# Vision tower on eight cores: second channel's G products ahead of the third Haar product, mixed products ahead of the third G, and products ordered by tile shape

**Profiler page.** One profiled execution on the slowest core, in us unless ns is written; L12 is line 12 of the kernel. 1 busy time (PEld: TensorE's weight loads), 2 busy tenths in 40 slices (PEclk: granted clock), 3 DMA queues, 4 the chain that ended last, 5 costly groups with the idle time before them and its releaser, 6 DMA issues.

```text
span 76.3 us, 1430 instructions; the slowest of 8 cores (75.9 to 76.3 us)
## 1 busy us (share of the span) xinstructions
PE 69.4 (91%) x540; PEld 51.8 (68%) x540; DVE 39.2 (51%) x146; ACT 28.3 (37%) x65; POOL 12.5 (16%) x34
## 2 busy tenths in 40 slices
PE   3989989999898999999996899998979999999970
PEld 3845757798567879797875645686458943887740
DVE  1032120998909758594982689853953740440230
ACT  1602224333345065010265727776146894200000
POOL 6519068700050230000000000000600000000000
DMA  0998899999999979997999961000000000002001
GB/s 0 230 147 222 273 289 341 288 284 227 275 251 225 209 170 242 225 215 152 273 442 386 350 262 41 0 0 0 9 0 0 0 0 0 0 0 58 2 0 61
DMA packets 3772, 11.73 MB, mean 154 GB/s; under 512 B 669, under 2 KB 2709, under 8 KB 3541
## 3 DMA queue, kind: packets, MB, share of 16 engines
q1 hardware_dynamic: 3478, 11.53, 56.7%
q10 hardware_dynamic: 288, 0.12, 0.8%
HBM read 11.44 MB, written 0.22 MB: 153 GB/s over the span
## 4 chain that ended last, share of the span: by engine, by line
PE 69%; DVE 9%; DMA 9%; ACT 5%; issue 2%; SPq 2%; DVEq 0%
PE PSUM L385 62%; DMA W1K<-w1k 9%; PE PSUM L586 2%; PE PSUM L601 2%; DVE ST L963 2%; ACT L787 2%; DVE BD L1027 2%; PE PSUM L687 2%; SPq L356 1%; SPq L355 1%; DVE SD L865 1%; DVE H L1055 1%; ACT X2T L845 1%; ACT KT L795 1%; DVE MV L967 1%
## 5 line engine op out<-in xcount | busy, mean ns | idle before, releaser
L385 PE MATMUL PSUM<-WARM 128*128 128x256 f32 x38 | 11.3, 443 | 1.2 <-DVE WARM L860 1.2
L385 PEld LDWEIGHTS PSUM<-WARM 128*128 128x128 f32 x38 | 8.3, 226 | 3.5 <-DVE WARM L860 1.2
L385 PE MATMUL PSUM<-LINED,DG 128*128 128x144 f32 (+2 forms) x60 | 9.1, 303 | 0.3 <-DVE LINED L937 0.3
L385 PEld LDWEIGHTS PSUM<-LINED,DG 128*128 128x128 f32 x60 | 8.4, 189 | 0.9 <-issue 0.9
L385 PE MATMUL PSUM<-X,WE 128*128 128x196 f32 (+1 forms) x48 | 6.9, 335 | 0.0
L1157 POOL TENSOR_SCALAR_AFFINE_SELECT DG<-V 128x1024 f32<-128x1024 f32 x4 | 4.4, 1092 | 14.8 <-DVE TL L905 5.6
L385 PEld LDWEIGHTS PSUM<-X,WE 128*128 128x128 f32 (+1 forms) x48 | 5.6, 163 | 1.3 <-issue 0.8
L1202 POOL TENSOR_TENSOR H2B<-H,BC 128x192 f32<-128x192 f32 x2 | 1.2, 586 | 26.8 <-DVE H L1055 26.8
L865 DVE TENSOR_TENSOR SD<-W1K 128x192 f32<-128x192 f32 x6 | 1.9, 354 | 7.0 <-DMA W1K<-w1k 7.0
L877 DVE SCALAR_TENSOR_TENSOR OLG<-LINED,V,OLG 128x196 f32<-128x196 f32 (+2 forms) x8 | 3.2, 405 | 3.5 <-ACT LINED L737 3.5
L385 PE MATMUL PSUM<-X2T,MW 96*128 96x180 f32 x24 | 4.2, 321 | 0.5 <-ACT X2T L845 0.5
(11 more groups left out here) (159 smaller groups left out, 113.7 us busy)
## 6 DMA issues: line engine op xcount, KB each, us to landing
A<-a SPq DMA_DIRECT2D x2, 2880.0 KB, 33.5
MW<-mw SPq DMA_DIRECT2D x2, 576.0 KB, 19.8
PW<-pww SPq DMA_DIRECT2D x2, 448.0 KB, 9.2
X<-x SPq DMA_DIRECT2D x3, 196.0 KB, 5.4
W1K<-w1k SPq DMA_DIRECT2D x3, 192.0 KB, 5.4
WE<-plw SPq DMA_DIRECT2D x3, 192.0 KB, 7.6
BC<-bcw SPq DMA_DIRECT2D x1, 384.0 KB, 11.0
WQK<-wqk SPq DMA_DIRECT2D x1, 288.0 KB, 11.9
```

Source lines behind the costliest of these rows:

```text
L385: return nc.tensor.matmul(out, lhsT, rhs, start=start, stop=stop)
```

**Timings so far.**

| what | before |
|---|---|
| time, median of 3 runs | 78.02 us (77.92 to 78.33) |
| profiled execution: time / span of the slowest core | 78.12 us / 76.3 us |
| spans of the eight cores | 75.9 to 76.3 us |
| TensorE busy | 69.4 us (91%) |
| VectorE busy | 39.2 us (51%) |
| ScalarE busy | 28.3 us (37%) |
| mean granted TensorE clock | 0.998 to 1.0 on every core |
| chain that ended last: TensorE / VectorE / DMA / ScalarE | 69% / 9% / 9% / 5% |
| products on `WARM` | 38 instructions, 11.3 us busy |

**Computes.**

```python
# patch embedding, two branches
loc = conv(x, pl_w, pl_b, stride=16)                      # local branch
loc = dwconv(gelu(loc), pl_dw, pl_pw, pl_pwb)             # 3x3 depthwise, then 1x1
g = wavelet_packet(x)                                     # 4 levels of Haar
g = gelu(conv(g, pg_w1, pg_b1))
g = gelu(dwconv(g, pg_dw, pg_pw, pg_pwb))
glob = conv(g, pg_w2, pg_b2)
gate = 0.5 * (tanh(alpha) + 1)
h = (1 - gate) * loc + gate * glob
h = relu(dwconv(h, f1...)); h = relu(dwconv(h, f2...)); h = dwconv(loc + h, f3...)
t = layernorm(tokens of h) * ln_g + ln_b                  # + class tokens
# attention: 12 heads of 16, keys used as values, softmax over keys, out projection, residual
# feed-forward: patches gelu(t @ W1 + b1) @ W2 + b2; six class tokens through pairs of
# five experts, of which a softmax gate keeps one; result added to the residual
```

**Patch.** Eight edits. In the embedding G 1 moves ahead of Haar 2 and mixed 0 ahead of G 2. The bias product reads a stationary operand of all 128 rows, of which only the first holds ones, where it had one row of ones. The local and w2 products swap the order of their A and P parts, with the readers on ScalarE and VectorE swapped likewise. The key transposes do both large ones ahead of both small ones. The class products take 96 stationary columns instead of 32, so the class rows lie 64 partitions further down. The third expert product goes ahead of the first transposes of the hidden rows.

```diff
             keep_clock(1, 7)
             embed_g(0)
+            embed_g(1)
             haar(2)
-            embed_g(1)
+            embed_mixed(0)
             embed_g(2).then_inc(emb_done, 1)
-            embed_mixed(0)
             embed_mixed(1)
...
+        FIRST_ROW = CST[:, 0:1].to_broadcast([128, 128])
...
-                    mm(t3[l - 1], ONES[0:1, :], BF3[0:1, :], True, False)
+                    mm(t3[l - 1], FIRST_ROW, BF3, True, False)
...
             def loc_from_a():
                 wa, _ = weights("loc")
-                mm(in_halves(PSUM[:, LOC_BANKS[0], 0:CA]), wa[:, 0:DA], padded(TL[:, :]), False, True).then_inc(loc_done, 1)
                 for j in range(2):
                     last = mm(PSUM[DB * j:DB * (j + 1), LOC_BANKS[1], 0:CP], wa[:, DA:D], half_of(TL[:, :], j), False, True)
                 last.then_inc(loc_done, 1)
+                mm(in_halves(PSUM[:, LOC_BANKS[0], 0:CA]), wa[:, 0:DA], padded(TL[:, :]), False, True).then_inc(loc_done, 1)
...
             pe.wait_ge(g2_ready, 2)
+            p_from_p("w2", W2_BANKS, G2P[:, :], False).then_inc(w2_done, 1)
             a_from_p("w2", W2_BANKS, G2P[:, :], False).then_inc(w2_done, 1)
-            p_from_p("w2", W2_BANKS, G2P[:, :], False).then_inc(w2_done, 1)
...
             def transpose_keys(n):
-                for i in range(NP):
-                    for k, parts in enumerate((DA, DB)):
+                for k, parts in enumerate((DA, DB)):
+                    for i in range(NP):
...
-            out_cls_rows = PSUM[0:CT, CLS_BANK, 0:D]
+            def class_product(column, rhs, start, stop):
+
+                return mm(PSUM[0:3 * CT, CLS_BANK, 0:D], CST[:, column - 2 * CT:column + CT], rhs, start, stop)
+
             for u in range(NU):
                 pe.wait_ge(h2_ready, u + 1)
-                mm(out_cls_rows, CST[:, C_CLS + u * CT:C_CLS + (u + 1) * CT], H2[:, tile_rows(u)], u == 0, False)
+                class_product(C_CLS + u * CT, H2[:, tile_rows(u)], u == 0, False)
...
             expert_hidden(1, [(a, HH, HH) for a in range(NQ)])
+            pe.wait_ge(hid_ready, 4)
+            expert_hidden(2, [(NQ, HQ * q, HQ) for q in range(NQ)])
             pe.wait_ge(hid_ready, HC)
             transpose_hidden(0, CPH * [128])
-            expert_hidden(2, [(NQ, HQ * q, HQ) for q in range(NQ)])
             transpose_hidden(1, CPH * [128])
...
-            mm(out_cls_rows, CST[:, C_SUM:C_SUM + CT], EU[:, :], False, True).then_inc(sum_done, 1)
+            class_product(C_SUM, EU[:, :], False, True).then_inc(sum_done, 1)
...
-            for j, (dst, n) in enumerate(((LMA, CA), (LMP, CP))):
-                act.wait_ge(loc_done, j + 1)
+            for n_done, (j, dst, n) in enumerate(((1, LMP, CP), (0, LMA, CA))):
+                act.wait_ge(loc_done, n_done + 1)
...
             dve.wait_ge(w2_done, 1)
             dve.wait_ge(lm_ready, 1)
+            nc.vector.scalar_tensor_tensor(out=CURP[0][:, :], in0=PSUM[:, W2_BANKS[1], 0:CP], scalar=TH[:, 3:4], in1=LMP[:, :],
+                                           op0=ALU.mult, op1=ALU.add).then_inc(curp_ready[0], 1)
+            dve.wait_ge(w2_done, 2)
+            dve.wait_ge(lm_ready, 2)
             nc.vector.scalar_tensor_tensor(out=padded(CURA[0][:, :]), in0=two_banks(W2_BANKS[0]), scalar=TH[:, 2:3], in1=in_halves(LMA[:, :]),
                                            op0=ALU.mult, op1=ALU.add).then_inc(cura_ready[0], 1)
-            dve.wait_ge(w2_done, 2)
-            dve.wait_ge(lm_ready, 2)
-            nc.vector.scalar_tensor_tensor(out=CURP[0][:, :], in0=PSUM[:, W2_BANKS[1], 0:CP], scalar=TH[:, 3:4], in1=LMP[:, :],
-                                           op0=ALU.mult, op1=ALU.add).then_inc(curp_ready[0], 1)
...
-            nc.vector.tensor_copy(YC[:, :], PSUM[0:NCT, CLS_BANK, 0:D]).then_inc(yc_ready, 1)
+            nc.vector.tensor_copy(YC[2 * CT:2 * CT + NCT, :], PSUM[2 * CT:2 * CT + NCT, CLS_BANK, 0:D]).then_inc(yc_ready, 1)
```

More of the change, by code:

```diff
@@ L110, in vit_tower @@
         WARM = sb("WARM", 256)
-        ONES = sb("ONES", 128)
         LINED = sb("LINED", 6 * 2 * (CP + LINE))
@@ L146, in vit_tower @@
         HX = sb("HX", NEXP * HC * CT)[:, :].rearrange("p (c t) -> p c t", t=CT)
-        GB, EU, YC = sb("GB", D), sb("EU", D), sb("YC", D, NCT)
+        GB, EU, YC = sb("GB", D), sb("EU", D), sb("YC", D)
         ST, MV, RS = sb("ST", 3 * NU * 6), sb("MV", 3 * NU * 2), sb("RS", 3 * NU)
@@ L376, in _ @@
             sp.wait_ge(yc_ready, 1)
-            sp.dma_start(out_cls, YC[:, :]).then_inc(cls_stored, 16)
+            sp.dma_start(out_cls, YC[2 * CT:2 * CT + NCT, :]).then_inc(cls_stored, 16)
             sp.wait_ge(main_stored, 16 * NU)
@@ L511, in _ @@
             pe.wait_ge(g2_ready, 2)
+            p_from_p("w2", W2_BANKS, G2P[:, :], False).then_inc(w2_done, 1)
             a_from_p("w2", W2_BANKS, G2P[:, :], False).then_inc(w2_done, 1)
-            p_from_p("w2", W2_BANKS, G2P[:, :], False).then_inc(w2_done, 1)
             t3 = [PSUM[:, T3_BANK[u], 0:D] for u in range(NU)]
             pe.wait_ge(ld_bc, 16)
+            pe.wait_ge(ld_cst, 16)
             pe.wait_ge(pads, 1)
@@ L1162, in _ @@
             gp.memset(KV[:, :, :, :], 0.0).then_inc(kv_ones, 1)
-            gp.memset(ONES[:, :], 1.0)
             gp.memset(P[:, :, :, S:ROWS], 0.0)
```

**Outcome.** Change in run time: -1.0%.

| | before | after |
|---|---|---|
| time, median of 5 runs | 78.16 us (77.92 to 78.33) | 77.51 us (76.98 to 78.47) |
| ratio to before, 95% interval | 1 | 0.9895 [0.9851, 0.9939] |
| profiled execution: time / span of the slowest core | 78.12 / 76.3 us | 77.08 / 75.4 us |
| spans of the eight cores | 75.9 to 76.3 us | 74.7 to 75.4 us |
| TensorE busy | 69.4 us (91%) | 66.6 us (88%) |

What follows compares the result with a forecast made beforehand. From 10 us to the end TensorE was taken as the bound, at full granted clock. Terms of 0.2 + 0.2 + 0.15 + 0.1 + 0.1 = 0.75 us off 78.02 us gave 77.3 us, range 76.8 to 77.9 us.

Steps and rivals of the forecast that it cites:

- The embedding: New product order in the embedding: third Haar product and third G about 0.2 us later, VectorE's 0.34 us wait mostly eaten; counted as nothing.
- The risk seen beforehand: Embedding: weight of the first mixed products lands at 11.5 us, third G 0.6 us later; part of the slower way to 78.4 us.
- Third expert product: Expert products: it occupies 0.79 us where four rounds of 0.16 us are 0.64 us, so 0.15 us goes.
- Key transposes: Key transposes: two shape changes fewer per call, but ScalarE waited only 0.20 us for the second call; 0.2 us saved.
- Bias products: One-row bias product, standing twice: in and out of its shape costs 0.2 us, about 0.1 us each goes; 0.2 us saved.
- Products of w2: The w2 products: 0.1 us saved, estimated by the same change of tile shape.
- Class products: Last class product saves 0.1 us; those ahead of the second norm give nothing, as VectorE's norm ends that stretch.
- The feared case: Bias and class products: wider stationary operands save nothing; part of the strongest way to slower, 78.4 us (chance of slower 0.08).

**Why the prediction was right, and where its terms were off.**

The forecast was 77.3 us (76.8 to 77.9 us), 0.75 us less than before, with a new order of the embedding that gives nothing and reordered products that give everything. The mechanism was right; two of its terms were too small, one came by another way, and one reached the end only in part. Measured: 77.51 us, ratio 0.9895 [0.9851, 0.9939], 0.82 us less.

**The main cause is the order of the products by tile shape, behind the embedding.** From the first depthwise product of f1 to the copy of the class rows, every core took 50.59 to 50.61 us before and 49.67 to 49.70 us after: 0.92 us less. With the embedding in its old order and all other edits kept this stretch took 49.66 to 49.69 us and the kernel 0.9881 [0.9770, 0.9992] of the time before. A product of 192 columns takes 0.32 us, and each change between 128*128 and 64*128 or 1*128 adds 0.20 us; leaving 128*64 adds 0.15 us and leaving 128*32 adds 0.12 us. Several small products in a row pay once. The Trainium skill, page "TensorEngine Tiling (Array Packing)", section Key Properties, says that changing the tiling mode drains TensorE. The row of products in alternating shapes agrees: its weight loads pause for 0.22 to 0.30 us at each change, and a change costs 0.12 to 0.20 us.

**The embedding, forecast as nothing: nothing was found.** With that order alone the ratio was 1.0005 [0.9942, 1.0068], and in the changed kernel f1 started at 23.18 us on the median core where it had started at 23.22 us. The reasoning held, with a size off: the third Haar product came 0.34 us later on the median core (forecast 0.2 us) and the G activation 0.43 us later (forecast about 0.2 us). On the slowest core the third G starts 1.55 us behind the third Haar product in both kernels (11.66 - 10.11 and 12.00 - 10.45), since the first mixed products took the place that the second G had: it is late by what the Haar product is late. The risk seen beforehand, that the mixed products wait for their weight, came true on two of the eight cores of the changed kernel's trace: there the weight loads paused for 1.11 and 0.97 us ahead of them, on the other six for 0.55 or 0.56 us, whether or not the trace names the weight. The local activation came 0.23 us earlier, but VectorE, still busy with G's taps, began the local ones at 17.27 us in both kernels. The 0.34 us for which VectorE had waited absorbed it. The new order also works against the rest of the change: it splits the mixed products in two, with two more changes of shape. Their weight loads stood in one block for 14.66 - 12.52 = 2.14 us before and stand in two for (12.00 - 11.19) + (14.34 - 12.86) = 2.29 us.

**Third expert product, forecast 0.15 us: 0.28 us.** The step that failed is the size of the term. It counted only the excess inside the expert block, 0.79 us against four rounds of 0.16 us, and left out the second change, which lengthens the transposes: six of them take 0.71 us in one piece and 0.47 + 0.39 = 0.86 us around the expert product. With this product alone put back, the part from the first expert product to the first down product took 4.38 us instead of 4.09 us, and the whole stretch 0.28 us more.

**Key transposes, forecast 0.2 us: 0.17 us, and for the reason given.** TensorE became 0.29 us faster in the first call and the two calls save 0.57 us, but ahead of the second one's copy ScalarE had waited only 0.20 us. With the old order alone put back the stretch grew by 0.17 us. The rest became a wait of TensorE's weight loads for ScalarE behind the transposes, 0.73 us in the changed kernel where they wait 0.34 us with the old order.

**Bias products, forecast 0.2 us: 0.26 us.** The forecast took 0.2 us for the way in and out of the one-row shape and booked half of it for each product. The 0.20 us are the way out alone. The way in costs the same in both kernels, as the last products ahead of the bias (`p_from_a`) are of 128*64 and are left for another shape in any case. The weight loads on `TAPA`, four of 128*128 and four of 128*64, start at 26.43 us before and at 26.19 us after, and the bias product follows 0.94 us behind in both (at 27.37 and 27.13 us). So two changes went, worth 0.4 us, and not all of it reached the end: the depthwise product behind began only 0.09 us sooner after its bias product. In the changed kernel's second case VectorE ended that product's input at 31.27 + 0.42 = 31.69 us and the weight loads follow at 31.81 us. With the one-row form alone put back the stretch grew by 0.26 us, of which two steps of 0.09 us are these starts; where the other 0.08 us comes from was not isolated.

**Products of w2, forecast 0.1 us by a saved change of shape: 0.10 us, by another way.** Between the first w2 product and the f1 depthwise product nothing was gained (2.93 us before and after, on the slowest cores), since VectorE now makes the 64-channel part first and TensorE waits 0.63 us for the other. The gain is behind it. Before, VectorE's taps on the 64-channel part ended at 25.76 us and held up the products that read them, which started at 25.81 us; after, the taps end at 25.19 us and TensorE goes from depthwise to these products 0.10 us sooner (25.81 - 23.38 = 2.43 us before, 25.57 - 23.24 = 2.33 us after). That this term came out at its size is luck. This reading is from the two traces; the edit was not run alone.

**Class products, forecast 0.1 us at the end and nothing ahead of the second norm: about 0.05 us at the end.** From the first down product to the class copy it takes 73.97 - 65.94 = 8.03 us before and 72.92 - 64.94 = 7.98 us after, on the slowest cores. The copy now starts right behind VectorE's last addition to the rows, which ends at 72.53 + 0.36 = 72.89 us, so more could not reach the end. From the `KV` products of attention to the experts, with the class products of the second norm between, the traces show another 0.04 us less (61.56 - 49.96 = 11.60 us and 60.85 - 49.29 = 11.56 us). Neither was run alone. The feared case, that the wider stationary operand saves nothing, did not come: 128*96 beside 128*128 costs nothing.

The term of the expert product was too small by 0.13 us and that of the bias products by 0.06 us. The five sizes read, 0.26 + 0.17 + 0.28 + 0.10 + 0.05 us, and the 0.04 us from the second norm make 0.90 us of the 0.92 us. The whole gain by the traces, 0.96 us on the median core (73.81 to 72.85 us), is above the 0.75 us forecast. The timed 0.82 us [0.48, 1.16] doesn't tell the two apart.

**What to carry to other kernels.**

Count the changes of tile shape on TensorE, not the small products: take the spacing of starts, subtract the time of the columns, and charge both the way in and the way out, here 0.12 to 0.20 us each. A change that stays in another form, as the one ahead of the bias products, gives nothing back. Before booking the sum, look at what the next product waits for: of 0.57 us saved in the key transposes only 0.17 us reached the end, as ScalarE had been idle for 0.20 us only. Filling a pause with other work can give nothing where it delays the product that feeds the chain of another engine, as G's taps on VectorE here.

A pause that the trace puts down to a load need not be a wait for it. Compare it with the same pause on a core where no load is named: both were 0.55 us here, and only the pauses of 0.97 and 1.11 us were waits.

**What the runs showed of the hardware that was not expected.**

- The cost of a change depends on the shape that is left: 0.20 us for 128*128, 64*128 and 1*128, 0.15 us for 128*64, 0.12 us for 128*32. The forecasts had about 0.1 us for any.
- A product of 96 stationary columns goes with 128*128 ones at no cost (14 weight loads in 2.25 us without a pause), where one of 32 columns pays.
- Behind the loads of the embedding all undisturbed cores take the same time to 0.03 us, so that differences of 0.1 us can be read from one trace, where the timed interval reaches 0.34 us to either side.
